# A mixture-of-experts block on one Trainium2 core: the combine weight arrives inside a tile's rows, and the vector engine picks its column by a register

### What is the reference?

```
combine = (jax.nn.one_hot(tki, E) * tkw[..., None]).sum(1)      # 1600 x 32, 8 of 32 nonzero in a row
g = jax.nn.silu(jnp.einsum('th,eih->tei', h, w_gate))
u = jnp.einsum('th,eih->tei', h, w_up)
routed = jnp.einsum('tei,ehi->th', g * u * combine[:, :, None], w_down)
```

### What was edited?

The rows come in one DMA of the whole record, 289 words for each of 128 rows, so the 32 combine weights arrive beside the 256 numbers. The second DMA, the tile `weight`, and SP's eight expert numbers at every eighth tile are gone. DVE reads the tile's expert out of row 1 of the table into a register (`expert_load`), one tile ahead and behind the copy of a result, and `gated_t` takes its scalar operand from column e + COMB of `rows`. Since a buffer grows from 257 + 1 to 289 words, there are 11 of them and not 12. PE's wait on `row_in` counts 16 for a tile and not 32.

```
-NROW = 12
+NROW = 11
-        rows = keep("rows", [P, NROW, COMB])
-        weight = keep("weight", [P, NROW])
+        rows = keep("rows", [P, NROW, REC])
...
-                    experts_of = registers(mybir.EngineType.SP, table[0:1, 1, some], NE - 1)
-                at, e = places_of[i % LOADED], experts_of[i % LOADED]
-                sp.dma_start(rows[:, b, :], recs[bass.ds(at, P), 0:COMB]).then_inc(row_in[b], 16)
-                sp.dma_start(weight[:, b:b + 1], recs[bass.ds(at, P), bass.ds(e + COMB, 1)],
-                             allow_slow_non_contiguous=True).then_inc(row_in[b], 16)
+                at = places_of[i % LOADED]
+                sp.dma_start(rows[:, b, :], recs[bass.ds(at, P), :]).then_inc(row_in[b], 16)
...
-                v.scalar_tensor_tensor(gated_t[:, n, :], opened_t[:, n, :], weight[:, i % NROW:i % NROW + 1], ps[:, 2 + n, FI:2 * FI],
+                v.scalar_tensor_tensor(gated_t[:, n, :], opened_t[:, n, :], rows[:, i % NROW, bass.ds(expert_of[i] + COMB, 1)], ps[:, 2 + n, FI:2 * FI],
                                        ALU.mult, ALU.mult).then_inc(t_gated, 1)
...
+            def expert_load(i):
+                expert_of[i] = v.value_load(table[0:1, 1, i:i + 1], min_val=0, max_val=NE - 1)
+
+            v.wait_ge(table_ready, 1)
+            expert_load(0)
             for i in range(NT + 2):
                 if i < NT:
                     gate(i)
                 if i >= 2:
                     result(i - 2)
+                if i + 1 < NT:
+                    expert_load(i + 1)
...
-                t.wait_ge(row_in[i % NROW], 32 * (i // NROW + 1))
+                t.wait_ge(row_in[i % NROW], 16 * (i // NROW + 1))
```

More of the change, by code:

```diff
@@ L693, in _ @@
                 shared_gate(k)
+            expert_of = {}
             def gate(i):
```

### What does the profiler show before the change?

One profiled execution on the slowest core, in us unless ns is written; L12 is line 12 of the kernel. 1 busy time (PEld: TensorE's weight loads), 2 busy tenths in 40 slices (PEclk: granted clock), 3 DMA queues, 4 the chain that ended last, 5 costly groups with the idle time before them and its releaser, 6 DMA issues.

```text
span 595.7 us, 11909 instructions
## 1 busy us (share of the span) xinstructions
PE 449.8 (76%) x3108; PEld 347.9 (58%) x3108; DVE 335.9 (56%) x985; ACT 209.3 (35%) x595; POOL 368.2 (62%) x305
## 2 busy tenths in 40 slices
PE   2887986687687683743178897988988798989854
PEld 2885665455455452422066786867767676868534
DVE  5984998888888852701124453554554454545324
ACT  3452553343333311000034353543444344544101
POOL 7560000677777756677417787887787878887700
PEclk9997995895895868775679898998999999999967
DMA  6377601224323369299238888888788888988685
GB/s 209 91 287 236 213 1 29 63 79 114 87 81 114 87 225 376 72 259 241 62 80 134 135 144 135 141 144 138 125 130 133 129 141 137 148 135 140 70 275 173
DMA packets 88352, 85.08 MB, mean 143 GB/s; under 512 B 29164, under 2 KB 78956, under 8 KB 88288
## 3 DMA queue, kind: packets, MB, share of 16 engines
q0 software_dynamic: 27056, 32.01, 32.1%
q1 hardware_dynamic: 58928, 49.92, 29.9%
q10 hardware_dynamic: 2304, 2.37, 1.5%
HBM read 40.44 MB, written 43.80 MB: 141 GB/s over the span
## 4 chain that ended last, share of the span: by engine, by line
POOL 27%; issue 23%; DMA 15%; PE 13%; DVE 11%; SPq 10%; ACT 1%; POOLq 0%
POOL chosen_rows L360 20%; DMA sum<-out_rows,rows 10%; POOL sum L380 5%; SPq L219 5%; PE ps L953 4%; DMA weight<-chosen_rows 3%; PE ps L969 2%; PE ps L743 2%; SPq L299 2%; SPq L298 1%; DVE xn L514 1%; SPq L307 1%; PE ps L945 1%; DVE prob L568 1%; POOL rstd L351 1%
## 5 line engine op out<-in xcount | busy, mean ns | idle before, releaser
L380 POOL DMA_INDIRECT sum<-out_rows,rows x131 | 202.7, 1547 | 70.9 <-DVE out_rows L710 31.2
L360 POOL DMA_INDIRECT chosen_rows<-rec,dest x128 | 127.8, 999 | 48.1 <-issue 41.4
L953 PE MATMUL ps<-w_all,hx 128*128 x524 | 140.2, 391 | 0.0
L698 DVE SCALAR_TENSOR_TENSOR opened_t<-th,ps 128x128 f32<-128x128 f32 x131 | 37.7, 287 | 138.4 <-ACT th L475 137.7
L953 PEld LDWEIGHTS ps<-w_all,hx 128*128 128x128 f32 x524 | 92.4, 197 | 7.7
L945 PE MATMUL ps<-cst,rows 128*128 128x128 f32 x262 | 52.8, 284 | 41.1 <-DMA weight<-chosen_rows 41.0
L969 PE MATMUL ps<-w_all,ax 128*128 x262 | 83.0, 399 | 0.9 <-ACT ax L481 0.9
L471 ACT ACTIVATE hx<-ps 128x256 f32<-128x256 f32 x131 | 50.3, 384 | 45.2 <-PE ps L945 44.6
L945 PEld LDWEIGHTS ps<-cst,rows 128*128 128x128 f32 x262 | 32.7, 145 | 56.8 <-DMA weight<-chosen_rows 48.0
L475 ACT ACTIVATE th<-ps 128x128 f32<-128x128 f32 x131 | 36.4, 278 | 68.2 <-PE ps L953 67.7
L969 PEld LDWEIGHTS ps<-w_all,ax 128*128 128x128 f32 x262 | 47.5, 194 | 17.4 <-issue 11.7
(11 more groups left out here) (147 smaller groups left out, 648.1 us busy)
## 6 DMA issues: line engine op xcount, KB each, us to landing
rows<-chosen_rows SPq DMA_DIRECT2D x131, 128.5 KB
w_all<-w_exp SPq DMA_DIRECT2D x6, 1536.0 KB, 11.9
w_all<-sum SPq DMA_DIRECT2D x12, 384.0 KB, 6.6
sum<-pad_rec SPq DMA_DIRECT2D x2, 1600.0 KB
chosen_rows<-pad_rec SPq DMA_DIRECT2D x17, 144.5 KB, 6.9
chosen_rows<-pad_rec ACTq DMA_DIRECT2D x16, 144.5 KB, 6.8
w_all<-w_exp SPq DMA_DIRECT2D x1, 2304.0 KB, 13.8
weight<-chosen_rows SPq DMA_DIRECT2D x131, 0.5 KB
```

Of the source, the lines that this page charges most:

```text
L360: pool.indirect_dma_start(out=recs, out_offset=bass.IndirectOffsetOnAxis(ap=dest[:, B, r:r + 1], axis=0), in_=rec[:, B, :], in_offset=None ...
L380: pool.indirect_dma_start(out=sums[n], out_offset=bass.IndirectOffsetOnAxis(ap=rows[:, i % NROW, TOKEN:TOKEN + 1].bitcast(U32), axis=0), i ...
L698: v.scalar_tensor_tensor(opened_t[:, n, :], th[:, n, :], 1.0, ps[:, 2 + n, 0:FI], ALU.add, ALU.mult).then_inc(t_open, 1)
L953: last = t.matmul(ps[:, 2 + i % 2, 0:D].rearrange("p (a n) -> p a n", n=P), hx[:, i % 3, k * P:(k + 1) * P], weights(i)[:, k:2 * KC:2, :], ...
```

### What were the times without the change?

| | |
|---|---|
| median of 3 runs | 596.64 us (594.11 to 597.42) |
| profiled execution: its own time | 597.49 us |
| profiled execution: its span | 595.7 us |
| up to the first load of a tile's rows | 298.6 us |
| first to last scatter (131 of them) | 309.5 to 563.4 us |
| busy share of the span | PE 76%, POOL 62%, DVE 56%, ACT 35% |

### What happened to the run time?

Change in run time: -1.4%.

The changed kernel took 588.93 us (median of 4 runs, 584.01 to 591.6), the kernel before 596.19 us in the same comparison: a ratio of 0.9861, 95% interval 0.9815 to 0.9906. It is 7.3 us faster between the medians and some 8 us by the ratio. The prediction said 585.0 and 580.5 to 593.0.

The account below looks back on a forecast made before the run. POOL's scatters, 1.85 us each, were taken to set the pace, with 13.4 us lost over their floor. Gains of 2.9 (start), 6.5 (late results) and 3.1 (landings), 12.5 us, from 597.49 gave 585.0, range 580.5 to 593.0.

Parts of the forecast that it names:

- SP's register loads and the start: Start of the stage: without the expert load and second DMA the first turn comes 2.6 to 3.2 us earlier, taken as 2.9.
- Late results: POOL's waits for `out_rows` after the first scatter, 6.5 us beyond 0.30 each, laid to SP's slow row loads; all to go.
- PE's waits for rows: In the stage they would remain in the trace, now released by landings, but POOL should not see them.
- Landings: POOL's waits for an earlier scatter's landing, 6.3 us beyond 0.30 each, laid to SP's bursts; half, 3.1 us, to go.
- the prediction's sign: Trace mark that the forecast was right: POOL takes 1.86 to 1.88 us a scatter in the stage.
- rival (a): POOL's waits only change their name, loads and scatters meeting as before; only the start is won, 594.6 us; chance 0.12.
- One buffer fewer: Row buffers, 11 for 12: a buffer's round sums to 16.5 of 20.35 us, 3.8 to spare; cost 0.
- DVE's load: DVE's register load of the expert, about 0.6 us, hidden beside or behind the copy; a tile 1.6 us; cost nothing.
- The small packets: Column's packets in the DMA engines: 0.12 us a tile removed, 0.08 added by longer rows; nothing saved to speak of.

Follow-up runs that it names:

- second profile: The changed kernel run again with nothing altered, as a yardstick: 590.96 us against 598.71 for the kernel before, ratio 0.9848.
- 16 buffers: Changed kernel with 16 row buffers in place of 11, five of them where the records stood: 589.69 us against 598.71 before, ratio 0.9845.
- thin rows: Changed kernel, row loads from the twelfth tile on bringing only the last 33 of 289 words (wrong values): 580.53 us against 597.55 before, ratio 0.9736.
- four sums: Changed kernel with four sums in HBM in place of three, so a scatter waits for the one four before: 588.3 us against 597.55 before, ratio 0.9882.
- fixed column: Kernel before, both DMAs and 12 buffers, SP loading no expert numbers and always taking expert 0's weight column: 592.54 us against 597.91 before, ratio 0.9888.

### Why the prediction came out, and the term that was off

The measured time lies in the range because two of its three terms were right and the range was wide. The point was 4 us too low, and 12.5 us of gain were forecast where 7 to 8 came.

- **SP's register loads and the start: right.** 2.9 us predicted, 2.91 measured, 2.94 in the second profile. Its make-up was a little off: 2.83 of it is the register load (2.6 predicted), and the second DMA, for which I allowed up to 0.6, gave 0.1.
- **Late results: right in place and size.** 6.5 us predicted to go; by each scatter's own copy they were 6.7 us and 0.3 are left. That the releasers' names gave nearly the same sum is luck: they put 0.7 us of other waits down to results and some 1.0 us of late results down to other causes. That PE's clock falls at some of its long waits was not in the prediction; the changed kernel has such falls too, but there they make next to no result late. PE's waits for rows stayed, as predicted, and POOL does not see them (16 buffers).
- **Landings: the step that failed.** I wrote that SP's bursts get in the way, and took half of 6.3 us as won. Nothing was won: the other waits went from 6.4 to 7.8 and 8.5 us, and a scatter takes 248.84 / 130 = 1.91 us where the prediction's sign was 1.86 to 1.88. By the releasers' names it looks otherwise, 5.7 us in 10 waits after 11.4 in 17; the rest only stands under other names, DVE's and "issue". 90 of the 120 loads that need a freed buffer now waited for it (75 at the issue, 15 at the register load), and POOL lost as much to landings as before. Runs with thin rows and with four sums show why: it is the bytes of rows beside the scatters, and only three scatters in flight, that make POOL wait, and both the change left as they were (share 0.84 in both windows of 310 to 430 us, with 135 and 145 GB/s; the column's packets, by my own reckoning, weighed 0.12 us a tile and the added words 0.08). I had the number that spoke against the gain, and took half of it for all that. The one slow issue beside the one slow landing was no evidence of cause. The sum with the measured terms is 2.9 + 6.4 - 1.4 (or 2.1) = 7.9 (or 7.2) us, and 7.3 were measured between the medians. The range held in spite of this term because it had been drawn as far as rival (a).
- **Rival (a)** thus came half true: POOL never short of results met more landings, but it paid 1.4 to 2 us and not 9.6.
- **One buffer fewer: free, but for a weaker reason.** It costs nothing in the changed kernel (12 and 16 buffers). Of the kernel before I would have said the same, and there it costs 12.7 us. My reckoning by the mean round left out that SP was itself at its limit, and that PE's clock falls at some of its long waits.
- **DVE's load: hidden in the stage, as predicted.** It takes 305 ns with 190 and 23 ns of register instructions behind it, and `opened_t` still waits for ACT. The register instruction ahead of `gated_t` adds 0.12 us (0.44 against 0.32), a little over the 0.1 predicted, and costs nothing either. The Trainium skill's floor of about 600 ns (DMA: Bandwidth & Descriptors, Latency and other measured facts) is not borne out here: 303 ns on PE and 305 ns on DVE. A second load takes a tile from 1.63 to 1.83 us; that is all the room there is under POOL's 1.85.
- **The small packets.** The Trainium skill's rule that a transfer below 512 B is not at line rate and costs a read-modify-write (the same page, Specifications) could have made them dear; that section names no price. The changed kernel's trace has 18866 packets fewer, 144 a tile. From 310 to 540 us the DMA share was 0.85 before at 1.95 us a tile, 0.91 with the fixed column at 1.93, and 0.85 after at 1.91: 1.66, 1.76 and 1.63 us of the engines' time a tile. That is 0.03 to 0.13 us less after the change, roughly, since other profiles of the changed kernel show 0.86 or 0.87; my reckoning had 0.04, and a small packet as dear as a row's would have made it about 0.6. Without the second DMA the stage fell from 251.2 us (fixed column) to 248.8 to 249.7, some 2 us in 131 tiles, and the other waits from 10.4 to 8 or 9. So the packets had a small weight; how much of the 2 us is theirs and how much the second issue's was not separated.

### What carries over to other kernels?

When three engines run at nearly one pace, count the sequencer that issues transfers as one of them: its register loads and issues are not in the busy time, and here it was 3% from the limit, which made a buffer worth 13 us. If PE runs dry for it, look at its granted clock behind the wait too. A wait's named releaser is only the last event before it; lay each consumer beside its own producer before you put a gain on it. And where a wait for a landing is left, ask both what delays the landing and how many are allowed in flight: either took 6 to 8 us off the stage here (the thinner rows only as a test, since they give wrong values), and a fourth sum for 112 of the 131 tiles kept most of that at no cost behind the last scatter.

### What did the runs show of the hardware that I had not expected?

A register load from SBUF took 305 ns on DVE for one word and 520 to 530 ns on SP for eight, but on SP the register instructions behind it, 0.26 us for each word, make 2.6 us of it. DVE's sequencer ran such a load beside its engine's copy: with one load `opened_t` waited for ACT in every tile, with two mostly for the sequencer. With three accumulating scatters of 128 rows of 1 KB in flight, POOL lost 7.8 us of 249 to their landings at a DMA share of 0.84 and 0.5 us at 0.72; with four in flight it lost nothing at 0.90. And PE's granted clock fell to 0.50 for some 3 to 4 us at some of its waits of 2 us and more (four times in the kernel before, seven with 11 buffers, three in the changed one).
